# A decoder layer on eight cores: time slices, query projections and key turns change places around a triangular solve, and a weight load waits for a later product

## The chip, the cores and the metric

The kernel runs on all 8 cores of one Trainium2 chip. The metric is the device time of the slowest core in microseconds (us). Three runs of the kernel before took 173.63, 174.87 and 177.19 us, a median of 174.87.

## The reference, cut to what matters

One decoder layer: x is (4, 512, 256), the context is (4, 1601, 256), all float32. First comes a delta-rule attention with gated paths, then a cross attention over the context and a gated MLP with integer weights, each followed by a residual and a layer norm. What the change touches is in the first part:

```
q, k, v = silu(dwconv(hs @ Wq)), silu(dwconv(hs @ Wk)), silu(dwconv(hs @ Wv))
beta = sigmoid(hs @ Wb)
# delta rule, chunk by chunk, q and k normalised
attn = where(strict, -(kb @ k.T), 0);  T = inv(eye - attn)
u = T @ v;  w = T @ kb;  u_i = u - w @ S;  S = S + k.T @ u_i
# paths of the mixture
paths = stack([dwconv(v, fir_s), dwconv(v, fir_m), dwconv(v, fir_l), delta_path, v])   # 3, 15, 64 taps
stats = mean, mean square, mean abs, norm of every path
logits = gelu(concat([hs, stats]) @ gW1 + gb1) @ gW2 + gb2
```

## The kernel before, in words

Each core computes 256 tokens of its own (Q) and the 256 ahead of them (W = 512 in all). The five engines run programs of their own, written out by hand in the order in which their work is issued, and meet only at semaphores; no scheduler and no planner moves anything. All memory is laid out by hand in one arena and the eight banks of PSUM.

PE, in the part around the change:

- The key and value projections (`project(0)` to `project(3)`, L687), and the products of keys with keys (L708). VectorE makes the small matrices from them and inverts them: 16 x 16 blocks, row by row, in 15 steps of two instructions (L1268, L1271). This is "the solve". At its end L1279 transposes the inverse into `u32`, and L1284 its transpose into `t32`.
- During the solve: v's last half is convolved as four products with diagonal matrices (L738), the query projections `project(4)` and `project(5)` run (L687), and the keys are turned (`turn(kT, ...)`, L748) into banks 4 and 5, from where ScalarE copies them (L496).
- The joins make 64 x 64 inverses from the 16 x 16 ones. Each is two products with a copy between them: m1 (L824, 64 small products) and m2 (L832, 64), then m1_next or m1n (L844, 32) and m2n (L853, 32). VectorE and ScalarE copy each intermediate result out of PSUM. There is one `join(q)` on VectorE for each off-diagonal block (L1288).
- The time slices (`windows`, L771): for the long filters, v is transposed in 16 overlapping windows of 80 tokens, each of four transposes into one bank. ScalarE copies each out (`keep_win`, L486, 80 x 512). Two banks, 5 and 3, serve in turn, so window w waits for the copy of w - 2. They stand two by two among the joins, and the last eight follow m2n.
- `sum_statistics` (L811) reduces blocks of gW1 that GpSimd has summed before.
- The filters (`filters(1)`, L794): after all 16 copies, 8 groups of 32 small products, between which stand local products (L880), norms (L867) and the products of `u_all` (L898). L924 and L932 begin the chain of states.

ScalarE (ACT) copies in the order in which PE makes the results; beside it stand two loads of activation tables (L449), for the square root of the key norms and for Silu. VectorE (DVE) does the four-tap convolution of the queries (`conv_q`, L1304, three instructions each) between join steps.

SyncE (SP) issues nearly all DMAs. gW1's rows come in five loads of 2 MB (`load_w1`, L293) into two slots, which GpSimd (POOL) sums in seven adds each (`sum_w1`, L405). The third load waits for m2's products and the first sum, the fourth for the second sum, the fifth for the third:

```
sp.wait_ge(m2_mm, 1)
sp.wait_ge(w1_add, W1_ADDS)
load_w1(sp, 2)
sp.wait_ge(w1_add, 2 * W1_ADDS)
load_w1(sp, 3)
```

## Time and profile before

| | us |
|---|---|
| median of three runs | 174.87 (173.63 to 177.19) |
| the profiled execution | 176.95 |
| its span on core 2, the slowest | 175.2 |
| spans of cores 0 to 7 | 167.9, 169.4, 175.2, 168.3, 170.1, 172.4, 167.2, 171.3 |
| their mean granted TensorE clock | 0.905, 0.906, 0.850, 0.918, 0.908, 0.888, 0.916, 0.895 |
| busy on core 2: PE, its weight loads, DVE, ACT, POOL | 154.3, 123.1, 81.3, 68.7, 53.7 |

The profile is one execution. Times count from the start of the core's span. A row of the view in order of time gives the start, the duration, the engine, the line, the tile written and read, the size, and in square brackets the idle time of the engine just before, with what ended it; "issue" means that nothing in the profile did.
### The profile page before, as it was taken

The page shows a single profiled execution, that of the slowest core. Times are in us where ns is not written, and L with a number is a line of the kernel's source. Part 1 is how long each engine was busy: PE and PEld are TensorE (multiplying, and loading weights), DVE is VectorE, ACT ScalarE, POOL GpSimd, SP SyncE. Part 2 cuts the span into 40 slices and gives each one's busy share as a digit, 9 for nine tenths or more (in the row PEclk, how much of TensorE's full clock was granted, in tenths as well). Part 3 has the DMA queues.
Part 4 walks back from the last instruction along what each step waited for, and adds up shares of the span by engine and source line. Part 5 has one row for each costly group of instructions (what it writes and reads, how often), then busy time and mean ns, then how long its engine had stood idle before and what let it go on. Part 6 is the DMA issues. An engine that isn't in the chain of part 4 may idle for free.

```text
span 175.2 us, 4558 instructions; the slowest of 8 cores (167.2 to 175.2 us)
## 1 busy us (share of the span) xinstructions
PE 154.3 (88%) x2010; PEld 123.1 (70%) x2010; DVE 81.3 (46%) x208; ACT 68.7 (39%) x129; POOL 53.7 (31%) x51
## 2 busy tenths in 40 slices
PE   7799998799987982999998999858869999999990
PEld 5349646687856872999776799543445799999980
DVE  1059788873484502024588055482172505034333
ACT  3037115662589810200303685112057394144430
POOL 5051999950069995980030000000020000000000
PEclk9999579855999655555799999975999999999998
DMA  5899999408994292007998999100000000000001
GB/s 78 237 332 324 330 239 183 104 4 273 269 277 157 60 337 90 4 6 178 244 270 231 291 380 343 48 0 0 0 7 0 0 0 0 4 0 0 4 0 60
DMA packets 9986, 23.49 MB, mean 134 GB/s; under 512 B 1549, under 2 KB 7758, under 8 KB 9166
## 3 DMA queue, kind: packets, MB, share of 16 engines
q1 hardware_dynamic: 8574, 22.01, 43.4%
q10 hardware_dynamic: 1392, 1.18, 2.5%
q8 instruction: 16, 0.26, 0.6%
q14 instruction: 4, 0.03, 0.1%
HBM read 22.14 MB, written 0.26 MB: 128 GB/s over the span
## 4 chain that ended last, share of the span: by engine, by line
PE 74%; DVE 10%; ACT 5%; issue 5%; DMA 4%; SPq 0%; DVEq 0%
PE psum L1132 7%; PE psum L1110 7%; PE psum L1183 6%; PE psum L898 5%; PE psum L794 5%; DMA arena<-in_xT_dram 4%; PE psum L771 4%; PE psum L811 4%; PE psum L1191 3%; PE psum L676 3%; PE psum L687 3%; PE psum L995 2%; PE psum L1055 2%; DVE psum L1271 2%; PE psum L1100 2%
## 5 line engine op out<-in xcount | busy, mean ns | idle before, releaser
L405 POOL TENSOR_TENSOR arena<-arena 128x512 f32<-128x512 f32 x35 | 43.9, 1279 | 19.0 <-DMA arena<-in_gW_dram 18.1
L449 ACT ACT_TABLE_LOAD x12 | 15.4, 1283 | 2.5 <-issue 2.3
L1110 PE MATMUL psum<-arena 128*128 128x512 f32 (+1 forms) x32 | 13.9, 582 | 1.4 <-ACT arena L600 1.4
L676 PE MATMUL psum<-arena 128*128 128x256 f32 x42 | 12.6, 455 | 1.2 <-DVE arena L1197 1.2
L436 POOL TENSOR_TENSOR arena<-arena 128x512 f32<-128x512 f32 x1 | 1.3, 1267 | 38.6 <-PE psum L1092 38.6
L794 PE MATMUL psum<-arena 80*32 80x24 f32 x512 | 8.4, 220 | 5.0 <-issue 4.3
L687 PE MATMUL psum<-arena 128*128 128x512 f32 (+1 forms) x24 | 11.5, 618 | 1.2 <-DMA arena<-in_xT_dram 1.2
L1132 PE MATMUL psum<-arena 128*128 128x128 f32 (+1 forms) x104 | 12.2, 276 | 0.0
L1132 PEld LDWEIGHTS psum<-arena 128*128 128x128 f32 (+1 forms) x104 | 11.8, 192 | 0.3 <-ACT arena L632 0.3
L794 PEld LDWEIGHTS psum<-arena 80*32 80x32 f32 x512 | 7.3, 144 | 6.6 <-issue 5.5
L1110 PEld LDWEIGHTS psum<-arena 128*128 128x128 f32 x32 | 6.3, 216 | 7.9 <-issue 6.0
L771 PE MATMUL psum<-arena 128*80 128x128 f32 x64 | 10.4, 314 | 1.4 <-ACT arena L496 0.7
L676 PEld LDWEIGHTS psum<-arena 128*128 128x128 f32 x42 | 9.4, 230 | 2.8 <-DVE arena L1197 1.2
L486 ACT ACTIVATE arena<-psum 80x512 f32<-80x512 f32 x16 | 9.1, 601 | 5.6 <-PE psum L771 5.6
L1183 PE MATMUL psum<-arena 128*128 128x128 f32 x96 | 11.0, 275 | 0.0
L1183 PEld LDWEIGHTS psum<-arena 128*128 128x128 f32 x96 | 11.0, 192 | 0.1
L1213 DVE SCALAR_TENSOR_TENSOR arena<-psum,arena 128x511 f32<-128x511 f32 (+2 forms) x9 | 6.6, 747 | 7.9 <-ACT arena L453 7.7
L771 PEld LDWEIGHTS psum<-arena 128*80 128x80 f32 x64 | 7.6, 135 | 3.2 <-ACT arena L486 1.4
L687 PEld LDWEIGHTS psum<-arena 128*128 128x128 f32 x24 | 5.0, 220 | 6.1 <-issue 3.9
L898 PE MATMUL psum<-arena 128*128 128x128 f32 x32 | 8.3, 441 | 0.0
L1384 DVE COPY arena<-psum 128x512 f32<-128x512 f32 x2 | 1.4, 692 | 14.3 <-PE psum L898 14.3
L898 PEld LDWEIGHTS psum<-arena 128*128 128x128 f32 x32 | 7.1, 328 | 0.2
(201 smaller groups left out, 269.2 us busy)
## 6 DMA issues: line engine op xcount, KB each, us to landing
arena<-in_gW_dram SPq DMA_DIRECT2D x5, 2048.0 KB, 14.1
arena<-in_taps_dram SPq DMA_DIRECT2D x2, 960.0 KB, 28.2
arena<-in_ctxT_dram SPq DMA_DIRECT2D x1, 1601.0 KB, 14.4
arena<-in_ctx_dram SPq DMA_DIRECT2D x1, 1536.0 KB
arena<-in_wgT_dram SPq DMA_DIRECT2D x1, 768.0 KB, 15.9
arena<-in_wuT_dram SPq DMA_DIRECT2D x1, 768.0 KB, 17.1
arena<-in_wdT_dram SPq DMA_DIRECT2D x1, 768.0 KB, 18.5
arena<-in_xT_dram SPq DMA_DIRECT2D x2, 256.0 KB, 6.2
```

The lines of the kernel that those rows point to most:

```text
L405: pool.tensor_tensor(y, x, sl(w1_raw, 0, P, r0 + (n + i) * HF, (1, HF)), ALU.add).then_inc(w1_add, 1)
L449: act.activation(scratch[:, i:i + 1], scratch[:, 0:1], function)
L486: act.activation(sl(win, 0, WIN, ct * P * BLK + b * WPB, (BLK, P), (1, WPB)), bank(WIN_BANK[w % 2], 0, WIN, 0, (1, P), (P, WPB)), ACT.Copy ...
L676: pe.matmul(bank(into, 0, P, 0, (1, 2 * P)), warm[:, 0:P], warm, start=True, stop=True, skip_group_check=True)
L687: last = pe.matmul(bank(PROJ_BANK[n], 0, P, 0, (1, size + before)), sl(w_in, 0, P, k * 3 * D + proj * D + ct * P, (1, P)), sl(xT, 0, P, k ...
L771: last = pe.transpose(bank(WIN_BANK[w % 2], 0, WIN, i * P, (1, P)), sl(vT, 0, P, ct * W + first, (1, WIN)), ident)
L794: last = pe.matmul(bank(FIR_BANK[u], BLK * h, BLK, j * FB * NF, (1, FB * NF)), sl(win, 0, WIN, c * BLK, (1, BLK)), sl(taps, 0, WIN, c * FB ...
L811: last = pe.matmul(bank(W1S_BANK, 0, P, half * D, (1, D)), sl(expand, 0, P, p * P, (1, P)), sl(w1_part, 0, P, p * HF + half * D, (1, D)), ...
L898: last = pe.matmul(bank(4 + t, 0, P, h * 2 * DV, (1, 2 * DV)), sl(u_all, 0, P, (t * H + h) * P, (1, P)), sl(vk, 0, P, uw_of(t, h, 0), (1, ...
L1110: last = pe.matmul(bank(4 * t + c, 0, P, 0, (1, w)), sl(qk, 0, P, k * Q + t * P, (1, P)), sl(ctx_t, 0, P, k * S_CTX + off, (1, w)), start= ...
L1132: last = pe.matmul(bank(2 * t, 0, P, m * P, (1, P)), sl(ctx_n, 0, kv, g * D + m * P, (1, P)), sl(pT, 0, kv, g * Q + t * P, (1, P)), start= ...
L1183: last = pe.matmul(bank(FFN_BANK[n], 0, P, i * P, (1, P)), sl(w, 0, P, k * HID + m * P, (1, P)), sl(x2T, 0, P, k * Q + t * P, (1, P)), sta ...
```

## The change

Nothing is computed in another way; instructions and waits change places.

- PE: windows 0 and 1 stand ahead of v's convolution, windows 2 to 7 behind it. The key turns and `project(4)` follow m1, `project(5)` follows m2 and the first turn of v. Windows 8 and 9 follow m1n. Both pairs of `sum_statistics` stand behind m2n, with windows 10 and 11 between them, and 12 to 15 follow.
- The first eight windows use banks 4 and 5, the second eight banks 5 and 3. The turned keys go to banks 0 and 3. m1 (L824) waits for seven kept windows instead of the kept keys.
- ACT: the copies follow PE's new order; both table loads stand ahead of the copies of the turned keys.
- DVE: `conv_q(4)` stands behind the transpose `t32_sum`, `conv_q(5)` behind the copy of m1_next; the four `place(q)` follow the copy of m2n.
- SP: the third weight load waits for m2n's products (`m2n_mm`) instead of m2's.

```diff
@@ -293,7 +293,10 @@
-        FIR_BANK, WIN_BANK = (3, 0, 2, 3), (5, 3)
+        FIR_BANK = (3, 0, 2, 3)
+
+        WIN_BANK = NWIN // CT // 2 * (4, 5) + NWIN // CT // 2 * (5, 3)
+        K_BANK = (0, 3)
...
@@ -345,7 +348,7 @@
-            sp.wait_ge(m2_mm, 1)
+            sp.wait_ge(m2n_mm, 1)
             sp.wait_ge(w1_add, W1_ADDS)
             load_w1(sp, 2)
             sp.wait_ge(w1_add, 2 * W1_ADDS)
...
@@ -484,37 +487,43 @@
+            keep_win(0)
+            keep_win(1)
             act.wait_ge(v_conv_mm, 1)
             act.activation(conv_dst(3), bank(PROJ_BANK[3], 0, P, 0, (1, W)), ACT.Silu).then_inc(silu_done, 1)
-            for n in (4, 5):
-                act.wait_ge(projected, n + 1)
-                act.activation(conv_y(n), q_src(n, 0), ACT.Copy, scale=conv_w(n, CONV_K - 1)).then_inc(q_tap, 1)
-            for i in range(2):
-                act.wait_ge(k_turned, i + 1)
-                act.activation(k_tok[:, i * 2 * D:(i + 1) * 2 * D], bank(4 + i, 0, P, 0, (1, 2 * D)), ACT.Copy).then_inc(k_kept, 1)
+            for w in range(2, NWIN // CT):
+                keep_win(w)
             load_table(ACT.Sqrt)
             act.wait_ge(s_step, 2)
             act.activation(rn, r2, ACT.Sqrt).then_inc(rooted, 1)
-            for w in range(4):
-                keep_win(w)
             load_table(ACT.Silu)
-            keep_win(4)
-            keep_win(5)
+            for i in range(2):
+                act.wait_ge(k_turned, i + 1)
+                act.activation(k_tok[:, i * 2 * D:(i + 1) * 2 * D], bank(K_BANK[i], 0, P, 0, (1, 2 * D)), ACT.Copy).then_inc(k_kept, 1)
...
+            first_tap(4)
+            first_tap(5)
...
@@ -726,20 +735,39 @@
+            windows(2)
             pe.wait_ge(made, DIAGS)
             pe.wait_ge(v_kept, 1)
             for k in range(CONV_K):
...
             last.then_inc(v_conv_mm, 1)
-            project(4)
-            project(5)
+            windows(NWIN // CT - done_win[0])
...
@@ -815,16 +821,17 @@
-            windows(2)
-
-            pe.wait_ge(k_kept, 1)
+            pe.wait_ge(win_kept, NWIN // CT - 1)
             pe.wait_ge(u32_ready, 1)
...
             last.then_inc(m1_mm, 1)
-            windows(2)
+            pe.wait_ge(silu_done, 4)
+            turn(kT, (0, 1), K_BANK[0], k_turned)
+            turn(kT, (2, 3), K_BANK[1], k_turned)
+            project(4)
             pe.wait_ge(u32_ready, 2)
             pe.wait_ge(m1_kept, 1)
...
             turn(vT, (0, 1), 2, v_turned)
-            windows(2)
-            sum_statistics(2)
+            pe.wait_ge(k_kept, 1)
+            project(5)
...
             windows(2)
-            sum_statistics(2)
             pe.wait_ge(t32_done, 1)
...
             turn(vT, (2, 3), 7, v_turned)
+            sum_statistics(2)
+            windows(2)
+            sum_statistics(2)
             windows(NWIN - done_win[0])
...
@@ -1315,13 +1324,12 @@
             join(1)
             join(3)
-            conv_q(4)
             dve.wait_ge(m2_mm, 1)
...
             dve.transpose(t32_sum, u32).then_inc(t32_done, 1)
-            conv_q(5)
+            conv_q(4)
...
...
             dve.tensor_copy(sl(m1_next, 0, C2, 0, (1, TH * C2)), bank(6, 0, C2, 0, (1, TH * C2))).then_inc(m1n_kept, 1)
+            conv_q(5)
             dve.wait_ge(made, ZEROS_SET)
-            place(0)
-            place(1)
...
+            for q in range(NQ):
+                place(q)
             scale_v(0)
-            place(2)
-            place(3)
             scale_v(1)
```

PE's program before, from v's convolution (L738) to the first filters (L794). L687 are projections, L748 turns, L771 windows, L824, L832, L844 and L853 the joins, L811 the statistics sums:

```order
L738 MATMUL psum<-arena 128x509
L687 MATMUL psum<-arena 128x260 x4
L748 MATMUL psum<-arena 128x128 x8
L771 MATMUL psum<-arena 80x128 x8
L824 MATMUL psum<-arena 32x16 x64
L771 MATMUL psum<-arena 80x128 x8
L832 MATMUL psum<-arena 32x16 x64
L748 MATMUL psum<-arena 128x128 x4
L771 MATMUL psum<-arena 80x128 x8
L811 MATMUL psum<-arena 128x256 x2
L844 MATMUL psum<-arena 32x32 x32
```

And the same place now (the lines are those of the changed kernel: L767 is the convolution, L753 are windows, L828, L839 and L851 the joins, L776 turns, L696 projections):

```order
L753 MATMUL psum<-arena 80x128 x8
L767 MATMUL psum<-arena 128x512
L767 MATMUL psum<-arena 128x511
L767 MATMUL psum<-arena 128x510
L767 MATMUL psum<-arena 128x509
L753 MATMUL psum<-arena 80x128 x24
L828 MATMUL psum<-arena 32x16 x64
L776 MATMUL psum<-arena 128x128 x8
L696 MATMUL psum<-arena 128x260 x2
L839 MATMUL psum<-arena 32x16 x64
L776 MATMUL psum<-arena 128x128 x4
L696 MATMUL psum<-arena 128x260 x2
```

Eight windows stand ahead of the first join product instead of two; turns and projections stand between the joins instead of windows and statistics sums.

The second place on PE, before, from m1n (L844) to the filters (L794):

```order
L844 MATMUL psum<-arena 32x32 x32
L771 MATMUL psum<-arena 80x128 x8
L811 MATMUL psum<-arena 128x256 x2
L853 MATMUL psum<-arena 32x32 x32
L748 MATMUL psum<-arena 128x128 x4
L771 MATMUL psum<-arena 80x128 x32
L794 MATMUL psum<-arena 32x24 x32
```

And now, from m1n (L851) to the filters (L800); L859 is m2n, L817 the statistics sums:

```order
L851 MATMUL psum<-arena 32x32 x32
L753 MATMUL psum<-arena 80x128 x8
L859 MATMUL psum<-arena 32x32 x32
L776 MATMUL psum<-arena 128x128 x4
L817 MATMUL psum<-arena 128x256 x2
L753 MATMUL psum<-arena 80x128 x8
L817 MATMUL psum<-arena 128x256 x2
L753 MATMUL psum<-arena 80x128 x16
L800 MATMUL psum<-arena 32x24 x32
```

Behind m2n there were eight windows in a row (32 transposes of L771); now there are two between the statistics sums and four at the end. PE's program is the same from the first filters on.

ScalarE's program before, from the copy of v's projection (L480): L490 is v's Silu, L493 the queries' first tap, L496 copies turned keys, L486 windows, L499 is the root of the key norms, L507 copies a join result.

```order
L480 ACTIVATE arena<-psum 128x512
L490 ACTIVATE arena<-psum 128x512
L493 ACTIVATE arena<-psum,arena 128x256 x2
L496 ACTIVATE arena<-psum 128x512 x2
L449 ACT_TABLE_LOAD
L449 ACTIVATE arena<-arena 128x1
L499 ACTIVATE arena<-arena 128x16
L486 ACTIVATE arena<-psum 80x128x4 x4
L449 ACT_TABLE_LOAD
L449 ACTIVATE arena<-arena 128x1
L486 ACTIVATE arena<-psum 80x128x4 x2
L507 ACTIVATE arena<-psum 32x512
```

And now: L489 copies windows, L495 is v's Silu, L504 copies turned keys, L508 is the queries' first tap, L514 and L520 copy join results.

```order
L483 ACTIVATE arena<-psum 128x512
L489 ACTIVATE arena<-psum 80x128x4 x2
L495 ACTIVATE arena<-psum 128x512
L489 ACTIVATE arena<-psum 80x128x4 x6
L452 ACT_TABLE_LOAD
L452 ACTIVATE arena<-arena 128x1
L500 ACTIVATE arena<-arena 128x16
L452 ACT_TABLE_LOAD
L452 ACTIVATE arena<-arena 128x1
L504 ACTIVATE arena<-psum 128x512 x2
L508 ACTIVATE arena<-psum,arena 128x256 x2
L514 ACTIVATE arena<-psum 32x512
```

The first taps and the key copies have moved from ahead of the first table load to behind the second, and the copies of the first eight windows from behind the tables to ahead of them.

## Rows read from the trace of the kernel before

**Rows 1.** The page, part 4: the chain that ended last, by engine.
```profile
PE 74%; DVE 10%; ACT 5%; issue 5%; DMA 4%; SPq 0%; DVEq 0%
```
**Rows 2.** In order of time, core 2, PE.
```profile
27.39 1.92 PE L687 MATMUL psum<-arena 128*128 128x260 f32 x8
29.15 1.03 PE L748 MATMUL psum<-arena 128*128 128x128 f32 x8
...
32.45 0.70 PE L824 MATMUL psum<-arena 32*32 32x16 f32 x62 [0.46 <-DVE arena L1279]
33.54 0.84 PE L824 MATMUL psum<-arena 32*32 32x16 f32 x66 [0.39 <-issue]
34.31 1.93 PE L771 MATMUL psum<-arena 128*80 128x128 f32 x8
36.17 0.93 PE L832 MATMUL psum<-arena 16*32 16x16 f32 x53
37.32 1.25 PE L832 MATMUL psum<-arena 16*32 16x16 f32 x75 [0.22 <-issue]
...
44.60 1.07 PE L771 MATMUL psum<-arena 128*80 128x128 f32 x8
45.51 1.03 PE L811 MATMUL psum<-arena 128*128 128x256 f32 x4
...
48.10 1.04 PE L771 MATMUL psum<-arena 128*80 128x128 f32 x8
...
52.05 1.14 PE L771 MATMUL psum<-arena 128*80 128x128 f32 x8 [0.19 <-ACT arena L486]
53.88 0.75 PE L794 MATMUL psum<-arena 80*32 80x24 f32 x64 [0.68 <-ACT arena L486]
```
**Rows 3.** In order of time, core 2, VectorE: the end of the solve.
```profile
31.24 1.06 DVE L1279 STREAM_TRANSPOSE arena<-arena 128x512 f32<-128x512 f32 x1
```
**Rows 4.** In order of time, core 2, ScalarE.
```profile
27.59 0.60 ACT L490 ACTIVATE arena<-psum 128x512 f32<-128x512 f32 x1 [4.01 <-PE psum L738]
...
30.89 1.28 ACT L449 ACT_TABLE_LOAD   x1
...
52.72 1.10 ACT L486 ACTIVATE arena<-psum 80x512 f32<-80x512 f32 x2 [0.22 <-PE psum L771]
```
**Rows 5.** In order of time, PE: three rows of core 0, one each of cores 4 and 2.
```profile
35.88 0.81 PE L832 MATMUL psum<-arena 16*32 16x16 f32 x75 [1.04 <-issue]
...
64.60 0.32 PE L794 MATMUL psum<-arena 80*32 80x24 f32 x7 [2.36 <-issue]
73.43 0.45 PE L924 MATMUL psum<-arena 64*64 64x64 f32 x9 [0.98 <-issue]
...
66.66 0.32 PE L794 MATMUL psum<-arena 80*32 80x24 f32 x7 [4.41 <-issue]
...
69.51 0.32 PE L794 MATMUL psum<-arena 80*32 80x24 f32 x7 [3.13 <-issue]
```
**Rows 6.** Stretches of core 0: busy time by engine, granted clock, DMA share, GB/s.
```profile
60.00:62.00 2.00, 2.00 (x74) 1.83 (x67) 0.33 (x1) 0.00 (x0) 1.92 (x3) 0.78 1.05 451
62.00:64.00 2.00, 0.24 (x27) 0.14 (x17) 0.82 (x2) 0.00 (x0) 1.92 (x2) 1.00 0.04 8
```
**Rows 7.** In order of time, core 2: SyncE's queue, then GpSimd.
```profile
38.60 1.43 SPq L293 DMA_DIRECT2D arena<-in_gW_dram  x2
...
58.67 0.33 SPq L293 DMA_DIRECT2D arena<-in_gW_dram  x1
...
49.53 18.14 POOL L405 TENSOR_TENSOR arena<-arena 128x512 f32<-128x512 f32 x14 [12.06 <-DMA arena<-in_gW_dram]
69.42 8.91 POOL L405 TENSOR_TENSOR arena<-arena 128x512 f32<-128x512 f32 x7 [1.74 <-DMA arena<-in_gW_dram]
```
**Rows 8.** A stretch of core 2, columns as in rows 6.
```profile
48.00:54.00 6.00, 4.68 (x48) 3.26 (x50) 3.72 (x5) 4.97 (x10) 4.47 (x4) 1.00 0.94 291
```
**Rows 9.** The chain that ended last, core 2, the last statistics sum.
```profile
93.19 0.88 PE psum L811 x4
```

54 lines of the change are left out of this document (28 added, 26 removed).

## The prediction

> **What bounds the kernel now.** I read the chain that ended last first [rows 1]: 74% of it is TensorE's, 10% VectorE's, 5% "issue", that is, time in which PE waited for nothing that the profile shows. So I followed PE in order of time through the stretch that the change reorders, from the values' convolution (L738) to the first filter product (L794) [rows 2]. On core 2, L794 begins at 53.88. Three things hold PE back in that stretch.
>
> First, the solve on VectorE: L824 (32.45) waits for the transpose L1279, which began at 31.24 and took 1.06 [rows 3]. Nothing that PE does earlier makes this start earlier.
>
> Second, the time slices. With no wait a pair of them costs 0.91 us (44.60 to 45.51). But the last four pairs take from 48.10 to 53.88, 5.78 us for 4 x 0.91 = 3.64 of work: ScalarE copies each slice (two in 1.10, last row of [rows 4]), only two banks serve them, and so a pair costs 1.33 and the last 1.83 (52.05 to 53.88) [rows 2].
>
> Third, "issue". It stands in the middle of a group of equal products, at the same record on every core: L824 after 62, L832 after 53, L794 after 57 of 64 [rows 2, 5]. From one such place to the next there are 66 + 8 + 53 = 127 records of PE (and as many weight loads). I take these for the ends of blocks of PE's program that are fetched one ahead, by DMA. On core 0 the L832 block came at 35.88, 1.04 late, with little other traffic. The L794 block came 2.36 late at 64.60, and before it the core's traffic had been 451 GB/s until 62, then 8 [rows 5, 6]: the fetch ends some 2 us after the bulk. On core 2 the same place cost 3.13, on core 4 it cost 4.41.
>
> The Trainium skill, "Runtime: NRT & Kernel Launch", section on instruction fetch mechanics, has the sequencer fetch 16 KiB blocks of 256 instructions through a DMA queue of its own, with the crossing "mostly hidden". The block size agrees (127 records and their weight loads); the "mostly hidden" does not, as the stalls of [rows 5] show. By the page the fetch terms below (D and E) would be nothing, and the sum -0.8; that is in rival 4.
>
> **The change, part by part.** Durations are of the profiled execution of core 2: 175.2 us of span in 176.95.
>
> *A. Six slices into the solve.* The slices wait on ScalarE, and there ScalarE waits for VectorE anyway. Before, 8 slices stood after the last join product (L853), at 5.78. After, w8 and w9 stand ahead of it (0.91), w10 and w11 between the two pairs of statistics sums (0.91), and only w12 to w15 are left at the end: 1.30 + 1.83 = 3.13. Together 4.95 against 5.78: **-0.8**. Bounds: nothing, if ScalarE is late for w10 and w11 too, because it now has L515 and L511 beside them; -1.9 if all go at 0.91 but for the last copy (5.78 - 3.64 is 2.1, less 0.2).
>
> *B. Does L824 still start on time?* It now also waits for seven kept slices. v's Silu (L490) began at 27.59 [rows 4]; the pair w0, w1 ahead of the convolution moves it by 0.91 to 28.50, ending at 29.10. Pairs at 1.32 then begin at 29.10, 30.42, 31.74; w6 is kept at 32.3, and u32 is ready at 31.24 + 1.06 = 32.30. **0**, bounds 0 and +0.6 (the whole copy). Behind it stand ScalarE's two table loads (1.28 each, [rows 4]), which move ahead of the k copies: those end near 32.8 + 3 + 1.1 = 36.9. Their only near reader on PE is project(5), which stands behind L832 and a turn and is reached after 37. That is covered; if the cover is gone, the cost is what the copy is late, 0 to 0.5. POOL's L425 also comes later (36.4), but the weight sums behind it must wait for their load.
>
> *C. The swap on PE.* Out of the stretch after L824 go three pairs (2.7 us). Into it come the k turns (L748, 29.15, 1.03) and both query projections (L687 at 27.39, 1.76 to the next row). 2.8: **0**. At half clock both double (a pair is 1.93 at 34.31 against 1.07 at 44.60), and the two statistics pairs (0.97 each, 45.51) move out of the slow part: within +-0.5. conv_q(4) moves behind the transpose t32_sum and conv_q(5) behind m1n's copy; VectorE had idle time there. place(0..3) and scale_v come behind m2n; filters need vb_ready only in their third group, 5 us on: nothing.
>
> *D. The block that came late in L832.* On full-clock cores it was 1.04 late [rows 5]; on core 2, slowed by its clock, 0.22. The places now fall at L824's record 54 and L832's record 41. Between them PE had about 0.7 (66 records) + 0.9 (a pair) + 0.6 (53 records) = 2.2 us of work, so the fetch took 2.2 + 1.04 = 3.2. Now it has 0.7 (74 records) + 0.9 (k turns) + 0.9 (one projection) + 0.5 (41 records) = 3.0. So some 0.3 stays: -0.7 on such cores, -0.1 on core 2. As the slowest of eight sets the time, I take **-0.5**; bounds 0 and -1.0.
>
> *E. The weight load moved.* SP issued loads 3 and 4 at 38.60, on L832's end, and load 5 at 58.67, when POOL had summed load 3 (landed 49.53) [rows 7]. Now it waits for m2n (L853): at full clock that is 32.4 + 1.2 + 0.9 + 0.9 + 1.2 + 0.3 (D) + 0.5 + 0.9 + 1.1 + 0.9 + 1.1 = 41.4 (L824, k turns, projection, L832, turn, projection, L844, pair, L853), and on core 2, with half clock until 43, some 46.4. So the loads come 5 to 8 us later. Their two times 2 MB take 14 us at the 291 GB/s of [rows 8]: until about 57 to 61 instead of 53. Load 5 (7 us) then runs in 62 to 74 instead of 59 to 66. The late blocks meet other traffic: that at L794's record 57, 2.4 to 4.4 us in the way of load 5, now falls between the two bursts and should cost some 0.3 (-2.3). The block before it, which came after the burst, now asks within it (+0.8). The one after it was early and now meets load 5 (+0.7). The last, in L924, 0.98 late on core 0, may meet the end of load 5 (+0.3). Sum **-0.5**. Bounds: -3 (the 2.36 to 3.13 vanish and nothing takes their place) and +5 (two blocks each as late as 2.5 us). It is the widest term; the middle is the ledger just given, mostly from the one row for each place.
>
> POOL's sums end 5 to 8 us later: load 5 issued at 66.6, landing 10.75 later as before (58.67 to 69.42), then 8.91 of adds, 86.3 on core 2. The last statistics pair stands at 93.19 [rows 7, 9]: so the sums are ready 6 us before it. The context loads wait for the same sums, but SP comes to them at about that time only. **0.**
>
> Sum: -0.8 + 0 + 0 - 0.5 - 0.5 = **-1.8**, for the profiled execution 175.15. It lies above the median shown (174.87; three runs, 173.63 to 177.19), so I shift the median: **173.1 us**. A difference of 2%, 3.5 us, is about what a measurement of this kernel can tell from none.
>
> **Rivals.**
> 1. *The fetches collide more, slower.* L794's middle block asks while loads 3 and 4 still run and is some 3 late; the L924 block asks while load 5 runs and adds 2 to its 0.98; the stall at record 57 stays at 2.4 or over. It decides where PE enters the filters' third quarter before the burst of 4 MB has ended, and the last filters before load 5 has. For it: core 4's 4.41. Against: on core 0 load 5 was over by 62 [rows 6], so its burst is short beside the filters. 174.87 - 1.3 + 5 = 178.6.
> 2. *The stalls vanish, faster.* The bursts lie where PE crosses no block or crosses slowly: D at -1.0, E at -2.5, A at -0.8: 170.6. For it: on core 2 the L832 stall was 0.22 only [rows 2], so timing alone removes one.
> 3. *The clock.* PE has only slices from 28.5 to 32.3, where it had projections too. If the clock falls there one stretch sooner, the small products of L824 and the turns go at half rate: a pair of slices costs 0.86 more (1.93 against 1.07), the two projections 1.7 more: +2, 175.1. Against it: from 48 to 54 PE had only slices, and 1.00 (the 2.4 GHz level) was granted throughout [rows 8]. The Trainium skill, "TensorE: Matmul & The Clock Gate", Part 4, says that transposes do not count as PE being busy; by it the clock should have dropped in that stretch, and the trace does not show that.
> 4. *The stalls only change place.* D and E come to nothing, be it that the fetches are hidden or that each stall saved turns up elsewhere; then only A is left, 174.1, and with B at +0.6, 174.7. For it: a later burst has as many blocks to meet as an earlier one. Against: they are longest where a burst is in the way.
>
> **How the numbers follow.** Forecast 0.50, rival 1 0.12, rival 2 0.18, rival 3 0.07, rival 4 0.13. Forecast's own range is 171.5 to 175. For 8 in 10 I go to 170.3 below (past rival 2's price by little) and to 176.9 above, which leaves out rival 1's full price. Faster by over 2% (below 171.4): rival 2 and the lower tail of the forecast, 0.24. Slower (above 178.4): most of rival 1, 0.10. Within: 0.66.
>
> **What would show it.** A: the last slices after L853 in two tight pairs and one double pair, 3.1 us for four. B: L824 released by VectorE, within 0.3 of 32.4. D: L832's stall under 0.5 on full-clock cores. E: the stall at L794's record 57 under 1 us, load 3 issued at 42 to 46, the sums done before the last statistics pair. L794 should begin 1 to 1.8 us earlier than before at the same clock. I am wrong if "issue" as a whole grows, if PE waits for ScalarE before L824, or if the low clock begins earlier and stays.

## The result, and the profile after

The changed kernel takes **177.41 us** (median of 4 runs, 176.04 to 177.97) against 174.55 of the kernel before on the same chip (4 runs, 173.63 to 177.19); by the ratio it is 1.011 times as long, 95% interval 1.006 to 1.016. The forecast of 173.1 was wrong in its sign, and 177.41 lies outside its range. Some executions of every kernel take a few per cent longer, most of them with one die at a lower clock; the ratios leave them out, the medians hold them, and the profiled executions of before, e4, e6, e7, e11 and e17 are among them (before by little), so the stretches read from those are rough.

The chain that ended last, by engine (it answers to [rows 1]: "issue" rose from 5% to 7%):

```profile
PE 73%; DVE 10%; issue 7%; ACT 4%; DMA 4%; SPq 0%; DVEq 0%
```

PE of core 2 in order of time, from the values' convolution to the first filters (it answers to [rows 2]; L753 is the slices, L828 and L839 the two solve products, L851 m1n, L817 the statistics sums, L800 the filters):

```profile
28.07 1.04 PE L753 MATMUL psum<-arena 128*80 128x128 f32 x8
...
32.07 0.64 PE L828 MATMUL psum<-arena 32*32 32x16 f32 x54 [0.19 <-ACT arena L489]
33.34 0.81 PE L828 MATMUL psum<-arena 32*32 32x16 f32 x74 [0.62 <-issue]
...
36.74 0.91 PE L839 MATMUL psum<-arena 16*32 16x16 f32 x87 [0.23 <-issue]
...
40.45 0.69 PE L851 MATMUL psum<-arena 32*32 32x32 f32 x32 [0.71 <-issue]
...
46.31 1.03 PE L753 MATMUL psum<-arena 128*80 128x128 f32 x8
47.60 1.13 PE L753 MATMUL psum<-arena 128*80 128x128 f32 x8 [0.25 <-ACT arena L489]
49.41 0.75 PE L800 MATMUL psum<-arena 80*32 80x24 f32 x64 [0.68 <-ACT arena L489]
```

So far the change does what it says: the filters begin at 49.41, where they began at 53.88 in [rows 2] (mean of the eight cores: 52.7 before, 49.8 after). The loss comes behind that. PE of core 0 from the filters on (it answers to [rows 5]; L889, L907 and L933 are products between and behind the filters):

```profile
51.95 0.40 PE L800 MATMUL psum<-arena 80*32 80x24 f32 x25
54.34 0.74 PE L800 MATMUL psum<-arena 80*32 80x24 f32 x39 [1.99 <-issue]
...
57.06 2.08 PE L907 MATMUL psum<-arena 128*128 128x128 f32 x8
61.79 1.07 PE L800 MATMUL psum<-arena 80*32 80x24 f32 x64 [2.66 <-issue]
...
67.00 0.32 PE L800 MATMUL psum<-arena 80*32 80x24 f32 x8 [1.24 <-issue]
...
73.44 1.42 PE L800 MATMUL psum<-arena 80*32 80x24 f32 x89 [0.43 <-issue]
...
77.04 0.70 PE L933 MATMUL psum<-arena 64*64 64x64 f32 x10 [0.71 <-issue]
```

SyncE's queue and GpSimd of core 0 (they answer to [rows 7], which are of core 2): loads 3 and 4 are issued at 43.58 on this core (36.74 before) and at 43.32 on core 2 (38.60 before). The sums end at 82.6, nine us before the last statistics pair (91.97 on this core), so nothing waits for them, as the forecast had it.

```profile
43.58 1.22 SPq L293 DMA_DIRECT2D arena<-in_gW_dram  x2
...
64.07 0.33 SPq L293 DMA_DIRECT2D arena<-in_gW_dram  x1
...
55.16 17.94 POOL L408 TENSOR_TENSOR arena<-arena 128x512 f32<-128x512 f32 x14 [15.71 <-DMA arena<-in_gW_dram]
73.71 8.92 POOL L408 TENSOR_TENSOR arena<-arena 128x512 f32<-128x512 f32 x7 [0.62 <-DMA arena<-in_gW_dram]
```

The record at which a stall stands tells which block is late. Mean over eight cores, before and after: the first place in the filters (record 25 or 26 of their second group) 0.5 and 0.9 us; the second (end of the first L907) 0.1 and **3.2**; the third (record 56 or 57) **2.6** and 0.2; the fourth (record 39 or 40 of the last pair of groups) 0 and 1.5; the fifth (in L924, now L933) 1.3 and 1.3. Together 4.5 before and 7.1 after.

The DMA view shows the fetches themselves: a queue of its own, one packet of 16 KB for each block. Three windows of core 0: from 54.30, at the stall's end (PE enters a block at 54.34), to 59.4, then 59 to 60, then 64 to 65.

```profile
q1 hardware_dynamic: 98, 1.54, 96.2%
...
q1 hardware_dynamic: 198, 0.31, 82.0%
q8 instruction: 1, 0.02, 6.0%
...
q8 instruction: 1, 0.02, 5.9%
```

For 5.1 us only bulk packets run; by 0.1 us windows the block's packet starts at 59.5 and takes 0.97 us (6.0% of 16 engines in 1 us), and PE goes on at 61.79, 1.3 us after it. The block entered at 67.00, under load 5, has its packet 4.1 us later. In the solve (entered at 37.3, packet at 38.4, the queues nearly empty) it was 1.1. For the second place the delay was 4.7 to 5.4 us on all eight cores. The next block is then entered with the queues nearly empty, and its packet starts 1.0 to 1.5 us later on seven cores. On core 0 it takes 2.7 us (61.79 to 64.5) although the share is 0.05 or less from 61 to 64.5; why is not known.

The granted clock of core 0 (window, busy time of PE, PEld, DVE, ACT, POOL, clock, DMA share, GB/s), after, then e1 (the third load issued early again) for the same window:

```profile
60.00:64.00 4.00, 2.21 (x69) 2.15 (x69) 0.00 (x0) 0.00 (x0) 3.84 (x4) 0.50 0.08 11
64.00:68.00 4.00, 2.76 (x72) 2.36 (x71) 1.16 (x2) 0.00 (x0) 3.86 (x5) 0.50 0.48 143
...
76.00:80.00 4.00, 3.18 (x83) 2.83 (x81) 1.22 (x3) 0.00 (x0) 3.92 (x5) 0.50 0.62 149
80.00:84.00 4.00, 4.00 (x56) 3.65 (x52) 2.41 (x7) 0.97 (x1) 2.55 (x3) 0.50 0.94 212
```
```profile
76.00:80.00 4.00, 3.85 (x75) 3.27 (x75) 2.34 (x6) 1.47 (x1) 0.00 (x0) 1.00 0.94 289
```

After, the 1.2 GHz level (0.50) lasts until 84; the stretch from L933 to the products of L1004 behind the last sums grew from 17.4 to 19.9 us in the mean. What follows it did not change (80.0 and 80.0). From the filters' end to the first product of L995 or L1004, the mean granted clock over the cores was 0.90 before and 0.67 after, with the same stall in L924 or L933 (1.3).

### The profile page after: what moved, and what is told of

Same layout as the page of the kernel before. It is cut to its first block, busy times and chain, and to the rows that moved or that the text cites. A ratio compares the mean times of both kernels' runs of the same rounds, so it can differ in the third digit from the quotient of the medians.

```text
span 174.2 us, 4560 instructions; the slowest of 8 cores (169.0 to 174.2 us)
## 1 busy us (share of the span) xinstructions
PE 149.4 (86%) x2010; PEld 119.6 (69%) x2010; DVE 79.4 (46%) x208; ACT 68.6 (39%) x129; POOL 53.4 (31%) x51
## 4 chain that ended last, share of the span: by engine, by line
PE 73%; DVE 10%; issue 7%; ACT 4%; DMA 4%; SPq 0%; DVEq 0%
PE psum L1141 7%; PE psum L1119 6%; PE psum L1192 6%; PE psum L696 5%; PE psum L907 4%; PE psum L800 4%; DMA arena<-in_xT_dram 4%; PE psum L817 3%; PE psum L1200 3%; PE psum L685 3%; PE psum L1004 2%; PE psum L1064 2%; PE psum L776 2%; DVE psum L1280 2%; DVE arena L1277 2%
## 5 line engine op out<-in xcount | busy, mean ns | idle before, releaser
L1119 PE MATMUL psum<-arena 128*128 128x512 f32 (+1 forms) x32 | 13.4, 565 | 1.4 <-ACT arena L609 1.4
L800 PE MATMUL psum<-arena 80*32 80x24 f32 x512 | 7.4, 212 | 7.7 <-issue 7.0
L696 PE MATMUL psum<-arena 128*128 128x512 f32 (+1 forms) x24 | 12.5, 664 | 1.5 <-DMA arena<-in_xT_dram 1.5
L685 PE MATMUL psum<-arena 128*128 128x256 f32 x42 | 12.0, 436 | 1.2 <-DVE arena L1206 1.2
L800 PEld LDWEIGHTS psum<-arena 80*32 80x32 f32 x512 | 6.6, 135 | 8.9 <-issue 7.7
L1119 PEld LDWEIGHTS psum<-arena 128*128 128x128 f32 x32 | 6.1, 210 | 7.5 <-issue 5.6
L685 PEld LDWEIGHTS psum<-arena 128*128 128x128 f32 x42 | 9.2, 223 | 2.8 <-DVE arena L1206 1.2
L1192 PE MATMUL psum<-arena 128*128 128x128 f32 x96 | 11.0, 275 | 0.0
L1192 PEld LDWEIGHTS psum<-arena 128*128 128x128 f32 x96 | 11.0, 192 | 0.1
L489 ACT ACTIVATE arena<-psum 80x512 f32<-80x512 f32 x16 | 8.8, 599 | 3.7 <-PE psum L753 3.5
L753 PE MATMUL psum<-arena 128*80 128x128 f32 x64 | 8.6, 277 | 0.8 <-ACT arena L489 0.8
L696 PEld LDWEIGHTS psum<-arena 128*128 128x128 f32 x24 | 5.4, 244 | 5.6 <-issue 3.2
L753 PEld LDWEIGHTS psum<-arena 128*80 128x80 f32 x64 | 6.6, 119 | 2.8 <-ACT arena L489 1.5
L907 PE MATMUL psum<-arena 128*128 128x128 f32 x32 | 7.5, 408 | 0.0
L604 ACT ACTIVATE arena<-arena 128x1 f32<-128x1 f32 x6 | 1.8, 295 | 13.2 <-DVE arena L1535 13.2
```

The lines of the kernel that those rows point to most:

```text
L489: act.activation(sl(win, 0, WIN, ct * P * BLK + b * WPB, (BLK, P), (1, WPB)), bank(WIN_BANK[w], 0, WIN, 0, (1, P), (P, WPB)), ACT.Copy).th ...
L685: pe.matmul(bank(into, 0, P, 0, (1, 2 * P)), warm[:, 0:P], warm, start=True, stop=True, skip_group_check=True)
L696: last = pe.matmul(bank(PROJ_BANK[n], 0, P, 0, (1, size + before)), sl(w_in, 0, P, k * 3 * D + proj * D + ct * P, (1, P)), sl(xT, 0, P, k ...
L753: last = pe.transpose(bank(WIN_BANK[w], 0, WIN, i * P, (1, P)), sl(vT, 0, P, ct * W + first, (1, WIN)), ident)
L800: last = pe.matmul(bank(FIR_BANK[u], BLK * h, BLK, j * FB * NF, (1, FB * NF)), sl(win, 0, WIN, c * BLK, (1, BLK)), sl(taps, 0, WIN, c * FB ...
L907: last = pe.matmul(bank(4 + t, 0, P, h * 2 * DV, (1, 2 * DV)), sl(u_all, 0, P, (t * H + h) * P, (1, P)), sl(vk, 0, P, uw_of(t, h, 0), (1, ...
```

## The experiments

All 18 in one table. "Filters" to "next" are means over the cores of the profiled execution, in us: when the filters begin, the "issue" stalls between then and 85, the length of the filters' stretch (first filter to L924/L933), and of the next (to L995/L1004 behind the last sums). The ratio is to the kernel before, run beside it, whose own median was 174.6 to 176.8 from one group of runs to another. The groups are after; e1 to e4; e5 to e8; e9 to e12; e13 to e15; e16 to e18. The intervals do not hold what differs between groups: e3 and e11, nearly the same kernel, have 0.962 and 0.942. So two ratios of different groups that lie within 2% of each other show no order.

| kernel | median us | ratio (95%) | filters begin | stalls | filters | next |
|---|---|---|---|---|---|---|
| before | 174.55 | 1 | 52.7 | 4.5 | 20.1 | 17.4 |
| after | 177.41 | 1.011 (1.006, 1.016) | 49.8 | 7.1 | 22.6 | 19.9 |
| e1 | 175.36 | 1.016 (1.010, 1.021) | 52.4 | 4.1 | 19.9 | 17.3 |
| e2 | 179.66 | 1.030 (1.014, 1.046) | 51.9 | 6.8 | 23.1 | 19.6 |
| e3 | 166.38 | 0.962 (0.956, 0.967) | 50.2 | 2.1 | 14.6 | 17.8 |
| e4 | 178.86 | 1.036 (1.031, 1.041) | 54.0 | 6.8 | 23.1 | 17.4 |
| e5 | 169.89 | 0.971 (0.959, 0.984) | 52.6 | 2.0 | 14.6 | 19.7 |
| e6 | 177.69 | 1.012 (1.001, 1.022) | 50.1 | 8.6 | 21.8 | 21.7 |
| e7 | 179.68 | too few runs | 53.1 | 5.3 | 20.9 | 18.8 |
| e8 | 178.21 | 1.011 (0.993, 1.029) | 54.1 | 4.4 | 21.5 | 17.1 |
| e9 | 177.71 | 1.006 (0.998, 1.014) | 53.8 | 3.7 | 15.7 | 24.4 |
| e10 | 177.84 | 1.019 (1.010, 1.028) | 50.0 | 6.2 | 20.2 | 22.3 |
| e11 | 168.11 | 0.942 (0.935, 0.949) | 50.4 | 2.0 | 14.6 | 18.4 |
| e12 | 175.84 | 0.997 (0.991, 1.002) | 52.6 | 3.6 | 16.3 | 23.5 |
| e13 | 175.51 | 1.008 (1.000, 1.016) | 50.2 | 5.2 | 19.5 | 20.1 |
| e14 | 181.79 | 1.043 (1.024, 1.062) | 50.1 | 3.1 | 16.2 | 32.4 |
| e15 | 174.48 | 1.001 (0.992, 1.009) | 52.1 | 5.0 | 17.6 | 21.2 |
| e16 | 179.65 | 1.020 (1.012, 1.028) | 49.9 | 3.2 | 17.4 | 29.2 |
| e17 | 184.60 | 1.041 (1.031, 1.050) | 49.0 | 3.0 | 16.2 | 34.5 |
| e18 | 178.55 | 1.019 (1.012, 1.025) | 51.8 | 2.8 | 16.8 | 27.6 |

### e1 and e2: the two halves of the change

e1 is the changed kernel with the old release of the third load; e2 is the kernel before with the new one.

```
-            sp.wait_ge(m2n_mm, 1)      # e1
+            sp.wait_ge(m2_mm, 1)
-            sp.wait_ge(m2_mm, 1)       # e2
+            sp.wait_ge(m2n_mm, 1)
```

> The changed kernel with its third weight load back behind m2's products; everything else stays. Theory 1 (the late burst collides with more of PE's program blocks): the third load is issued near 38.2 again instead of 43.2, the stall ahead of the third group of filters (2.2 to 4.3 us now) falls under 1 us, the sum of stalls behind the filters' start goes from 7.1 (mean over cores) back to about 4.5, and the filters still start near 49.8 (before: 52.7). The time falls to 172 to 173, below the kernel before. Theory 2 (the new order on PE, ScalarE and VectorE costs the time itself): the time stays within 1 us of the changed kernel's 177.4.

> The kernel before with only the wait of the third weight load moved behind m2n's products. Theory 1: the filters start at 52.7 as before, the loads 3 and 4 are issued near 46 and run to about 60, so the blocks that PE needs at 54 to 62 come late; stalls behind the filters' start grow from 4.5 to about 7, and the time is 3 to 4 us above the kernel before (178). Theory 2: the load edit is harmless, within 1 us of before.

The late release alone cost 3% (e2), and its trace has the changed kernel's stalls: 6.8 us behind the filters' start and 19.6 for the next stretch. That part came as expected. e1 missed: I had it faster than before, and it is 1.6% slower by the ratio (by its profiled execution the mean core is no slower: 169.7 us of span against 170.2). The new order's gain is gone there before the filters begin (52.4), mostly because loads 3 and 4 now meet a block in the last slices. PE of core 1 of e1:

```profile
50.12 0.82 PE L753 MATMUL psum<-arena 128*80 128x128 f32 x6 [3.40 <-issue]
```

The mean of this stall over the cores is 1.6 us of the 2.6 by which e1's filters begin later than the changed kernel's. So the order moves PE into the traffic, as the release moves the traffic onto PE. The two halves do not add: alone they cost 1.6% and 3.0%, together 1.1%.

### e3, e5 and e11: no late loads

The weight loads 3 to 5 are left out; POOL's sums add what lies in the buffers. e3 is made of the changed kernel, e5 of the kernel before, and e11 is e3 with the sums held back to their times after the change.

```
+            if p >= 2:
+                return
...
-                pool.wait_ge(w1_in[p], 16)
+                if p < 2:
+                    pool.wait_ge(w1_in[p], 16)
+                elif p == 2:
+                    pool.wait_ge(m2n_mm, 1)      # e5: m2_mm
+                else:                            # e11 alone, for p >= 2
+                    pool.wait_ge(fir_mm, {2: 1, 3: 1, 4: FGROUPS}[p])
```

> The changed kernel without the DMAs of its third, fourth and fifth weight load (the sums then run on old data, from m2n on, so the gate's logits are not the reference's). Theory 1: the stall ahead of the third filter group and the one in the middle of a later filter group vanish or fall under 0.5 us, only the one in L933 stays (two block ends only 2 us of work apart); the sum behind the filters' start falls from 7.1 to 1 to 2 us, TensorE's clock comes back to full sooner, and the time falls by 5 to 7 us to about 171. Theory 2: stalls in the middle of equal products have nothing to do with the traffic, the sum stays near 7 and the time within 1 us of 177.4.

> The kernel before without the DMAs of the weight loads 3 to 5 (POOL's third sum waits for the solve's second product instead). It is the partner of e3: the two differ by the new order alone, with nothing for the fetched blocks to collide with. Theory 1 (the blocks of PE's program arrive late because bulk loads stand in front of them; the reorder itself is worth its 2 to 3 us at the filters' start): here 168 to 169, that is 2 to 3 above e3's 166.4, stalls in the filters under 1 us in all. Rival (the reorder is worth nothing even undisturbed, since the filters wait for something else): within 0.7 of e3, 166 to 167. In either case before less this is what the collisions cost before, some 6 us, against 11 after.

> e3 (the changed kernel without the DMAs of the loads 3 to 5) with POOL's sums held back to the times they have in the changed kernel: third and fourth behind the first filter group (from about 54), fifth behind the last. It parts the two things that e3 took away at once. Theory 1 (the fetches collide with the DMA traffic): 166 to 168, as e3. Rival 3 (POOL's adds beside the filters and the states, by the memory port or the late sums, are what is slow): 172 or over.

Without the loads the filters take 14.6 us in either order. The loads cost about 3% in the old order and about 5% in the new one; e3 fell 11 us below the changed kernel where I had 5 to 7, since it lost the collisions of the old order too. e11, with the late sums, has filters of the same 14.6 us, and its time is within the 2% of e3's that groups differ by, so it is the DMA traffic, not POOL's adds. e3 against e5 is 0.962 against 0.971, and 50.2 against 52.6 for the filters' start: without loads the new order brings the filters forward by 2.4 us. In whole runs its worth is less sure. The intervals overlap, the two belong to different groups, and of the 3.8 us between their mean spans 1.9 lie in the next stretch, where PE's program is the same and the mean granted clock was 0.91 in e3 and 0.76 in e5.

The clock also falls without any late load. Core 0 of e3:

```profile
52.00:56.00 4.00, 4.00 (x88) 3.67 (x79) 1.42 (x4) 3.66 (x7) 4.00 (x4) 0.50 0.01 4
56.00:60.00 4.00, 4.00 (x78) 3.63 (x77) 1.16 (x2) 0.00 (x0) 3.84 (x4) 0.50 0.02 4
60.00:64.00 4.00, 4.00 (x211) 3.67 (x214) 0.76 (x2) 1.09 (x2) 3.92 (x4) 0.75 0.02 4
```

PE was busy for 4.00 of 4.00 us in each and the clock came back in the third; in the changed kernel PE was busy for 2.21 and 2.76 of 4.00 in 60 to 68, and it did not come back until 84. That stalls keep the level low is only a reading of this: e2 and e6, with stalls of 6.8 and 8.6 us, had 0.67 and 0.69 in the next stretch and e1, with 4.1, had 0.93, but e5, with 2.0 us of stalls, had 0.76.

### e4: the places moved

24 tiny products at the start of PE's program, 48 records in the profile, shift every block's end towards the front.

```
+            for i in range(24):
+                q = i % NQ
+                pe.matmul(bank(5, C2 * q, C4, 256, (1, C4)), sl(warm, C2 * q, C4, 0, (1, C4)), sl(warm, C2 * q, C4, 0, (1, C4)),
...
```

> The changed kernel with 24 tiny products more (32x16 by 16) right behind the first warm-up products, where PE waits for x anyway. Theory 1 (program blocks of some 127 records): every stall place moves 48 records earlier in the program: the one in L839 after 41 records is gone from there and stands inside the key turns or the end of L828, the one in L851 after 32 moves into L696 or L776, the one in L933 after 38 moves into L800's last group (54 before its end or so). The time changes by what the places then meet, within 2 us either way. Theory 2 (the stall belongs to the instruction at its place): the places stay.

The last stall, in L933 after 38 records in the changed kernel, stands on core 0 in the last filters (L804 here) after 119 of 128: 38 + 9 = 47 records earlier. The second place, at the end of the first L907 in the changed kernel, stands after 25 of 64 records of the filters ahead of it: 39 + 8 = 47 earlier.

```profile
59.55 0.74 PE L804 MATMUL psum<-arena 80*32 80x24 f32 x39 [3.89 <-issue]
...
73.86 0.35 PE L804 MATMUL psum<-arena 80*32 80x24 f32 x9 [1.92 <-issue]
```

It is places in PE's program, not kinds of product, that stall. The time is worse than the changed kernel's, 3.6% over before instead of 1.1% (mean spans 173.9 and 172.2), so where the blocks end matters too. How much of that is stalls is not taken apart: the filters begin 4.2 us later in e4, and the stalls before them grew by about 1 us.

### e6, e7 and e8: packets an eighth as long

Each of the loads 3 to 5 goes as 8 DMAs of 2 KB a partition (after; before; e1).

```
+            pieces = 8 if p >= 2 else 1
+            n = ROWS * HF // pieces
+            for i in range(pieces):
+                queue.dma_start(sl(w1_raw, 0, P, s * ROWS * HF + i * n, (1, n)), ...
```

> The changed kernel with each of the weight loads 3 to 5 sent as 8 DMAs of 2 KB a partition instead of one of 16 KB; the same bytes to the same places at the same moments. In the changed kernel's trace a block's packet starts 4 to 5 us after PE entered the block before it when a load is under way, and 1 us when none is. Theory 1a (it waits behind a fixed number of packets of 16 KB, each 0.9 us of its DMA engine): with packets an eighth as long it starts within 1.5 us, the stalls in the filters fall from 7 to under 2.5 us, the clock is not lost, and the time is 169 to 171. Theory 1b (it waits behind a fixed number of bytes): no change, 176 to 178. Rival 2 (the stalls are no fetches at all but something of the PE queue): no change either, and the packet's start does not move.

> The kernel before with the same splitting of the weight loads 3 to 5 into 2 KB packets. Theory 1a: the stalls in the filters (4.5 us over the mean core) fall under 2, 170 to 172 against 174.5 of before. Theory 1b and rival 2: 174 to 176.

> The new order of PE with the third weight load released by the solve's second product as before (e1's kernel, 175.4) and the 2 KB packets. Theory 1a: the stall of 2 to 3.4 us that e1 had in the last slices (47 to 50) goes too, the filters start at 49.5 instead of 52.4, and this is the fastest of the four with all loads: 168 to 171. Theory 1b and rival 2: as e1, 175 to 176.

Theory 1a fell: in sum the stalls of none of the three are shorter than its partner's, and none is faster. So what stands ahead of a fetch is not a fixed number of packets. Only e6's time lies where theory 1b put it; e7 and e8 came out above their ranges.

### e9, e10 and e12: the fifth load behind the filters

```
             sp.wait_ge(w1_add, 3 * W1_ADDS)
+            sp.wait_ge(fir_mm, FGROUPS)
             load_w1(sp, 4)
```

> e1's kernel (the new order of PE, the third weight load released by the solve's second product) with the fifth load held until PE has ended the last group of filters. Theory 1 (each block of PE's program that is asked for while a bulk load runs comes 2 to 4 us late, whatever the size of its packets): loads 3 and 4 still cost their one late block in the last slices (2 to 3 us before the filters), but the filters' second half meets nothing: the stalls after the filters' start fall from e1's 4.1 to about 2, the clock is not lost at 73 to 88, and the last sums end near 84, just ahead of the last statistics pair: 171 to 173. Rival 2 (the late sums or the load in the way of the filter's re-sends and PE's next stretch give it back): 175 or over.

> The changed kernel with the fifth load held until the last group of filters. Loads 3 and 4 still run in 44 to 59, so the two late blocks at the filters' second group and after their first states remain (4 to 5 us together); the one of the last group (1.6) goes and the clock comes back sooner: theory 1 says 173 to 175 against 177.4. Rival 2: the sums end at 89 or later and hold the last statistics pair: 177 or over.

> The kernel before with the fifth load held until the last group of filters. Its stall at the record 57 (2.3 to 4.4 us) stood in the way of that load: theory 1 says it falls under 1.2, the filters' stretch from 20.1 to 17 us, and the time is 171 to 173. If load 5 is not what made that block late, 174 to 176.

The stall at record 57, 2.6 us in the mean of before, is gone in e12 (0.59 and 0.68 on two cores, none on six), and the filters take 16.3 instead of 20.1. That part of e12's expectation held; e9's stalls, 3.7, did not fall to the 2 that I had, nor e10's by as much as expected. The time did not follow: the next stretch took 23.5 instead of 17.4, with the load's stall now in L925 or L978, with a mean granted clock of 0.70 instead of 0.90, and with the filters' re-sends, issued on the same queue right behind the load, landing late. VectorE of core 2 of e12, waiting for them:

```profile
86.10 0.95 DVE L1357 TENSOR_REDUCE arena<-arena 128x12 f32<-128x768 f32 x1 [3.63 <-DMA arena<-arena]
```

e9 and e10 show the same (24.4 and 22.3), and rival 2 of their expectations held: the load's cost follows the load.

### e13 to e18: less in the queues at a time

e13 (on e1), e15 (on before): pieces of 1 MB, each issued when the one before has landed. e14 (on e1): pieces of 512 KB. e16 (on e1), e17 (on after), e18 (on before): pieces of 256 KB, two under way, each issued when the one two before it has landed. The edit shown is that of e13 to e15.

```
+            for i in range(pieces):
+                if p >= 2 and i + p > 2:
+                    queue.wait_ge(w1_in[p if i else p - 1], 16 * (i or pieces))
+                queue.dma_start(...)
```

> e1's kernel (new order, third load released by the solve's second product) with the loads 3 to 5 in pieces of 1 MB, each issued only when the one before it has landed, so that never more than 1 MB stands in the DMA engines. Theory 1c (a fetch waits behind the bytes that stand in the queues, up to some 4 to 5 us of them): 1 MB is 3.5 us, so the wait falls only from 4 to 5 us to at most 3.5 and on average 2: the stalls before and after the filters' start fall from 7.3 together (e1) to about 4.5, and the time to 172 to 174. Theory 1d (a fetch takes its share of the bandwidth while bulk is under way, however little stands in the queue): no change in each late block, and one more of them as the traffic lasts longer: 175 to 177.

> As e13 with pieces of 512 KB. Theory 1c: at most 1.8 us of bytes stand ahead, so a fetch waits under 2 us and the stalls in the filters fall under 2.5 us, with the filters' stretch near 16 us. The loads take longer (12 pieces of 3.5 to 4 us: to about 82), so the last sums and the filters' re-sends come late and the time may still be 174 to 178; what is read is the stretch of the filters. Theory 1d: the stretch stays at 20 us or over.

> The kernel before with the pieces of e13. Theory 1c: 172 to 174, the stall at the record 57 (mean 2.6) under 1.5. Theory 1d: 174.5 to 177.

> e1's kernel (new order, third load released by the solve's second product) with the loads 3 to 5 in pieces of 256 KB, never more than two of them under way, so that 512 KB stand in the DMA engines as in e14 but without its gaps. e14 showed the filters at 16.2 us (e1: 19.9) and lost it again because its last load ended at 82. Theory 1c: here the loads end near 73 and the last sums near 83, the stalls in the filters stay near 3 us, the filters start at 50 and their stretch is 16 to 17 us: mean span 166 to 167, time 171 to 172.5, faster than both kernels. If two pieces under way hold a fetch as the whole load did: 174 to 176, as e13. If the loads come too slowly (the last sums after 88): 175 or over.

> The changed kernel, third load released by m2n as the change has it, with the pieces of e16. Theory 1c: the late release then costs no blocks but only time on the sums, which end near 89: if that holds the last statistics pair, 174 to 176; if not, 172 to 173. Theory 1d: 177 or over.

> The kernel before with the pieces of e16. It shows what the new order is worth once the fetches are not held: theory 1c has it at 173 to 174.5, 1.5 to 3 us slower than e16, with the filters starting 2 us later (52.4 against 50). If it equals e16 within 0.7, the new order is worth nothing beside the loads.

When the packets of the blocks start, core 0, from 48 to 73 us, as far as read (by 0.1 us windows of the DMA view; one of after at 49.7 that fits no place of PE is left out):

| kernel | starts | gaps |
|---|---|---|
| e3, no loads | 51.1, 54.8, 58.9, 63.8, 68.4 | 3.7, 4.1, 4.9, 4.6 |
| e14, 512 KB at a time | 49.2, 53.4, 57.1, 61.3, 65.0 | 4.2, 3.7, 4.2, 3.7 |
| e13, 1 MB at a time | 48.8, 55.4, 61.2, 66.0, 71.2 | 6.6, 5.8, 4.8, 5.2 |
| e16, two of 256 KB | 54.2, 58.9, 63.0 | 4.7, 4.1 |
| e6, 2 KB packets, all queued | 48.6, 57.6, 61.2, 66.2, 72.3 | 9.0, 3.6, 5.0, 6.1 |
| after, 16 KB packets, all queued | 51.7, 59.5, 64.5, 71.1 | 7.8, 5.0, 6.6 |

In e14 the blocks come at the pace of a kernel without loads, although loads run through that stretch (135 GB/s in 50 to 62 of core 0). In e16 they nearly do from 54.2 on; the packet ahead of that one started at 47.7, 6.5 us earlier. PE of e14 at the place that cost 1.99 after the change, and DMA's queues in its window 50 to 62 with three blocks among the bulk:

```profile
51.42 0.74 PE L805 MATMUL psum<-arena 80*32 80x24 f32 x39 [0.40 <-issue]
```
```profile
DMA packets 435, 1.62 MB, mean 135 GB/s; under 512 B 48, under 2 KB 48, under 8 KB 432
...
q8 instruction: 3, 0.05, 1.7%
```

The stalls are as theory 1c, the bytes ahead, had them for the small pieces: 3.1 us (e14), 3.2, 3.0 and 2.8 (e16 to e18) against 2.0 without loads and 4.1 to 7.1 with whole ones. At 1 MB they were 5.2 and 5.0, no gain, and e13 came out where theory 1d put it, e15 at the edge of that range. But small pieces also move fewer bytes in a second: in 50 to 66 the eight cores had 139 to 148 GB/s in the mean in e14 and e16 to e18, with the DMA engines busy for 0.46 to 0.55, and 193 to 198 GB/s with 0.58 to 0.69 in before, after, e13 and e15. So by the sums alone fewer bytes ahead and a lower rate are not parted. What parts them is where the packets start in e13. PE of core 0 enters a block at 51.4, 57.87 and 63.62, and the packets start at 55.4, 61.2 and 66.0, each time as the piece of 1 MB under way runs out:

```profile
54.00:55.00 1.00, 0.85 (x4) 0.68 (x4) 0.59 (x2) 0.99 (x3) 1.00 (x1) 0.50 0.90 377
55.00:55.50 0.50, 0.00 (x0) 0.00 (x0) 0.00 (x0) 0.50 (x2) 0.42 (x2) 0.50 0.17 49
55.50:56.00 0.50, 0.00 (x0) 0.00 (x0) 0.00 (x0) 0.43 (x2) 0.50 (x1) 0.50 0.00 0
...
60.50:61.00 0.50, 0.50 (x11) 0.28 (x13) 0.02 (x1) 0.00 (x0) 0.00 (x0) 0.50 0.88 264
61.00:61.50 0.50, 0.50 (x47) 0.50 (x50) 0.50 (x1) 0.00 (x0) 0.00 (x0) 0.50 0.59 80
61.50:62.00 0.50, 0.34 (x27) 0.21 (x16) 0.50 (x2) 0.00 (x0) 0.42 (x1) 0.50 0.00 0
```

The last three columns are clock, DMA share and GB/s. Core 1 has packets at 53.1, 59.1 and 63.6, and core 3 at 60.5 and 65.6: the share is 0.02 or less in the whole microsecond behind four of these five, and 0.17 in that of 59.1. Core 5 has 54.0 and 59.1 in the same way and one at 64.9 that is 1 us ahead of the end. So in e13 a fetch does not take a share of the bandwidth beside the load, as theory 1d has it; it comes when the piece ahead of it has gone or nearly so, although the time of e13 fell where 1d had it. At 1 MB that is still a wait of 2.4 to 4.0 us, which is why e13 gained nothing.

Nowhere did it pay. I had not priced how slowly paced pieces run, nor that SyncE, waiting for pieces, comes late to the filters' re-sends. SyncE's queue, VectorE in order of time and one of PE's groups of e16, core 0 (the last: group, busy, mean ns, idle before):

```profile
66.83 15.31 SPq L299 DMA_DIRECT2D arena<-in_gW_dram  x8
82.24 3.03 SPq L287 DMA_DIRECT2D arena<-arena  x4
```
```profile
88.09 0.95 DVE L1373 TENSOR_REDUCE arena<-arena 128x12 f32<-128x768 f32 x1 [10.58 <-DMA arena<-arena]
```
```profile
L996 PE MATMUL psum<-arena 64*64 64x64 f32 x48 | 3.2, 243 | 10.1 <-DVE arena L1424 9.8 <-issue 0.2
```

The re-sends go out at 82.24, where the changed kernel sent them at 75.5. VectorE waits 10.58 us for them, and PE 9.8 us for VectorE. My expectations for the times of e14 and of e16 to e18 all missed on this. No kernel with all its loads beats the kernel before by more than its interval. The next stretch of e13 and e15 is longer than their partners' too, 20.1 and 21.2 against 17.3 and 17.4.

## Why the prediction was wrong, point by point

**A, slices into the solve: right.** The last four took 3.1 us as worked out (46.31 to 49.41 on core 2).

**B, L824 (now L828) on time: its size right, its releaser wrong.** It starts at 32.3 in the mean (32.6 before), but ScalarE's copy of the seventh slice releases it on six of eight cores, as in the row at 32.07 above. The cost stayed inside the bounds.

**C and rival 3, the clock in the solve: rival 3 came on one core only.** In 32 to 42 seven of eight cores had 1.00 after the change, where the eight had 0.57 to 1.00 before; core 5 fell to 0.52 (0.83 before), and its filters begin last, at 51.8. The sum had nothing for this gain, which with A is why the filters begin 2.9 us earlier instead of 1 to 1.8. It comes with the order and not by chance: from 28 us to the filters' start the mean granted clock over the cores was 0.88 to 0.92 in the seven kernels of the old order and 0.94 to 0.99 in ten of the thirteen of the new one (0.93 in e1, 0.89 in e9, 0.86 in e4).

**D: half right.** The solve's second product stalls for 0.35 us in the mean instead of 0.89, but the block behind it, at record 32 of L851, which I did not list, takes 0.6. The gain is next to nothing: all stalls before the filters went from 1.6 to 1.5.

**E: here the sum failed.** The mechanism was right: the stall at record 57 went (predicted -2.3, measured -2.4), and those on its two sides came; the one in L924 stayed as it was (predicted +0.3), and the first place, which the ledger left out, took 0.4 more. The entry "the block before it, which came after the burst, now asks within it (+0.8)" was mis-sized: it is **3.2**. The rows of a block in the way of a load said 2.36 to 4.41 [rows 5]; I had priced this one at a third of that without a row. The block after it was put at +0.7 and cost 1.5. With them E is +2.6 in stalls instead of -0.5. On core 0 the 2.66 us of this stall are the 5.2 until the packet started, 1.0 for the packet and 1.3 until PE went on, less 4.8 of work that PE had.

**What the sum had no term for:** the clock behind the stalls. The next stretch, with no edit in it and the same stall of 1.3, took 2.5 us more at a mean granted clock of 0.67 instead of 0.90. What kept the level low there is not shown. The forecast gave "the clock" a rival of its own, in the wrong place.

By means over cores the account closes: -2.9 (filters' start) + 2.5 (their stretch) + 2.5 (the next) + 0 = +2.0 for the mean span, 170.2 to 172.2. Rival 1 came nearest, at 178.6; it had 0.12. Its first part came, a late block in the way of loads 3 and 4 (3 predicted, 3.2 measured). Its other two did not: the stall at record 57 did not stay, and the one in L924 did not grow. So that its price lies 1.2 us from the measured 177.41 is in part luck, as the 2.5 us of clock fill the place of these two. What counted against it was that one core's burst had ended by 62 [rows 6]: that showed the old traffic's end, while the change moved the traffic.

The Trainium skill, "Runtime: NRT & Kernel Launch", section on instruction fetch mechanics, calls crossing a block boundary "mostly hidden". Without traffic the stalls of e3 and e5, 2.0 us behind the filters' start, are near to that; under whole 2 MB loads 4.1 to 8.6 us do not agree with it. The Trainium skill, "DMA: Bandwidth & Descriptors", section on queues, rings and completion order, has a DMA engine change between queues only after a whole packet of several descriptors. By that, elements of 2 KB instead of 16 KB should let a fetch in sooner; e6 to e8 do not show it.

What stays open is how many bytes stand ahead of a fetch under whole loads (its packets came 4.7 to 5.4 us after the block ahead was entered, and the first place's came in the middle of the burst, so it is not always all that is queued), and what keeps the clock low in the next stretch. That the second place after the change has so much more (3.2) than the first (0.9) is in part PE's own work: on core 0 the two packets started 4.9 and 5.2 us after the block before was entered, but PE had 5.6 us of work to cover the first and 4.8 for the second. Sending the re-sends on another queue than the paced loads was not tried.

## What to carry to other kernels

When a bulk load is moved in a kernel whose TensorE runs many small products, list the ends of its program's blocks and price every block that is asked for under the new burst from the trace: the delay until its packet starts (3 to 5 us under 2 MB loads here), the packet (1 us) and some 1.4 us more, less the work that TensorE has between the two places. By that difference the stalls under a burst here went from nothing to 4.4 us on a core, so no middle serves for all. Add a term, or a rival, for the stretch behind, where the clock can stay at its lower level. And an order that brings TensorE forward can lose its gain by reaching the same traffic sooner, as e1 did, mostly in one stall of the last slices.
